# First attention by pairs of heads: scores of two heads in the two 64-row halves of TensorE's array, unmasked queries, both heads' transposes ahead of the values

## The chip, the cores and the metric

The kernel runs on one NeuronCore of a Trainium2 chip. Five engines work side by side and meet only through semaphores: TensorE (PE; matmuls and transposes, with PEld as its weight loads), VectorE (DVE), ScalarE (ACT), GpSimd (POOL) and SyncE (SP, which here issues DMAs). The metric is the device time of one execution in microseconds.

## What is computed

Four layers, each an attention followed by a mixture of experts, on x of 4 sequences x 256 tokens x 128. Only the first attention (`a0` in the code) is touched:

```python
xn = layer_norm(x, g1, b1)            # here x is ctx_1024: 4 x 512 x 128
ln_lat = layer_norm(latents, g2, b2)  # latents: the normed 4 x 256 x 128 tokens
q = ln_lat @ Wq
kv = jnp.concatenate([xn, ln_lat], axis=1) @ Wkv
k, v = jnp.split(kv, 2, axis=-1)
...                                   # 16 heads of 64
weight = jnp.einsum('bhld,bhnd->bhln', q * scale, k * scale)
weight = jnp.where(full_mask[:, None, None, :], weight, neg)
weight = jax.nn.softmax(weight.astype(jnp.float32), axis=-1).astype(q.dtype)
out = jnp.einsum('bhln,bhnd->bhld', weight, v)
...
return out @ Wout
```

So for each sequence and each of 16 heads, 256 queries meet 768 keys, with an inner dimension of 64. All of it is in float32.

## The kernel before

Two sequences (`r` = 0, 1) are resident at a time, and a loop of two turns covers the four. In each turn the phases a0, f0, a1, f1, a2, f2, a3, f3 run, each for r = 0 and then for r = 1, so a0 runs four times in all. The order on every engine is written out by hand, and semaphores (`a0_scores`, `a0_biased`, `a0_exped`, `a0_turned`, `a0_pt_dve`, `a0_pt_act`, `a0_av`, `a0_linv`, `a0_r`, `a0_oT`) carry each step to the next engine. A float32 matmul appears in the profile as two passes of TensorE, a transpose as one.

a0 begins with projections. Keys of two heads share one tile of 128 partitions, `keysT[:, c, :]` (head 2c in partitions 0 to 63, head 2c+1 in 64 to 127). The queries are evicted twice from PSUM, each time multiplied by `rowmask`, which zeroes the partitions of the other head, so that `qm` holds 16 tiles of 128 partitions. Banks 6 and 7 of PSUM alternate as the projections' output, VectorE empties one and ScalarE the other.

Then the work is cut into 32 units `u`: one head, 128 queries. Two units that stand next to each other are the two heads of a chunk `c` at the same query tile. For one unit:

- TensorE, `scores(u)`: two matmuls over 128 partitions (half of them zeros), 512 keys into bank 2*(u%2) and 256 into the bank behind it (lines 615, 616). It waits for `add_bias(u-2)`, which empties these banks.
- VectorE, `add_bias(u)`: reads the scores, adds the mask, takes the row minimum (line 1107).
- ScalarE, `exps(u)`: the exponential with its row sum (line 873).
- TensorE, `turn(u)`: six 128x128 transposes (line 635), three into bank 4, three into bank 5. The first three wait until VectorE has emptied bank 4 of unit u-1, the others until ScalarE has emptied bank 5.
- VectorE and ScalarE, `copy_turned(u)`: bank 4 (line 1116) and bank 5 (line 881) into `probT`.
- TensorE, `av(g)` for two units together: 24 passes in two column tiles of the array, 64 output partitions each (line 662). After each second `av`, `spread_inverses(c)` transposes the inverse sums (line 643), ScalarE copies the output (`copy_out`, line 890), and VectorE multiplies it (`scale_out`, line 1136); the inverses come from `inverse(c)` (lines 1124, 1129).

TensorE's loop has scores(i), turn(i-3), and in every second turn av of the two units five and four back. So between the transposes of two units there are always scores of another unit. VectorE's loop has add_bias(i) and copy_turned(i-3). Into the loops of all engines steps of the next phase are slotted: LayerNorm of the next tokens (`ready_spread`, `ready_normed`, `ready_normed_twice`), their transposes (`turn_x`, `ready_context`), and when the next phase is f0 its router (`route`, `ready_logits`, `ready_weights`). At the end of a0, `begin` issues the first matmuls of the next phase before the output projection.

Of the kernel before, what the change touches and what calls it, by code (L numbers as in the profile page):

```python
# [22 lines left out]
P = 128  # L23
# [16 lines left out]
def build(nc, a, out):  # L40
# [12 lines left out]
    with ExitStack() as ctx:  # L53
# [174 lines left out]
        def since(t, r, name):  # L228
# [6 lines left out]
            if t[0] == "a":  # L235
                nj, nch, units = len(proj_jobs()), HEADS // ATT[t]["hpc"], HEADS * NT
                if t != "a0" and name in ("proj", "ev_act", "ev_dve"):
                    return 8 if name == "ev_dve" else 9
                return {"proj": nj, "ev_dve": (nj + 1) // 2, "ev_act": nj // 2, "qproj": HALF,
                        "qm": HALF, "qm_act": HALF, "scores": units,  # L240
# [261 lines left out]
        def _(pe):  # L502
# [45 lines left out]
            def projections(t, r, part):  # L548
# [6 lines left out]
                for kind, j in proj_order()[:6] if part == 0 else proj_order()[6:]:  # L555
                    if kind == "q":
                        if j >= 2:

                            pe.wait_ge(s[t + ("_qm_act" if j % 2 else "_qm")], since(t, r, "qm") + 2 * (j // 2))
# [30 lines left out]

            def attention(t, r, after):
                nk, hpc, rows = ATT[t]["nk"], ATT[t]["hpc"], ATT[t]["rows"]
                half = nk // P // 2
                if t == "a0":
                    nj = len(proj_jobs())
                    pe.wait_ge(s[t + "_ev_dve"], since(t, r, "ev_dve") + (nj + 1) // 2)
                    pe.wait_ge(s[t + "_ev_act"], since(t, r, "ev_act") + nj // 2)
                U = HEADS * NT

                def scores(u):  # L600
                    h, qt = unit(t, u)

                    if t == "a0":
                        pe.wait_ge(s[t + ("_qm_act" if h // 2 % 2 else "_qm")],
                                   since(t, r, "qm") + 2 * (h // 4) + h % 2 + 1)
                    else:

                        pe.wait_ge(s[t + "_ev_dve"], since(t, r, "ev_dve") + (4 if u == 1 else 2 * (h // 4) + 2))
                        pe.wait_ge(s[t + ("_qm_act" if h % 4 >= 2 else "_qm")],
                                   since(t, r, "qm") + 2 * (h // 4) + h % 2 + 1)  # L610
                    if u >= 2:
                        pe.wait_ge(s[t + "_biased"], since(t, r, "biased") + u - 1)
                    if t == "a0":
# [3 lines left out]
                    else:  # L617
                        m = mm(ps[:, 2 * (u % 2), :], qst_m[:, h, P * qt:P * qt + P], kst[:, h // 4, :],  # L618
                               start=True, stop=True)
                    m.then_inc(s[t + "_scores"], 1)  # L620

                def turn(u):
                    pe.wait_ge(s[t + "_exped"], since(t, r, "exped") + u + 1)
                    if t != "a0" and u == 0:
# [3 lines left out]
                    ago = 1 if t == "a0" else 2  # L628
                    for g in range(2):

                        if u >= ago:
                            pe.wait_ge(s[t + ("_pt_act" if g else "_pt_dve")], since(t, r, "pt_dve") + u - ago + 1)
# [12 lines left out]

                def av(g):

                    (c, qt), units = divmod(g, NT), range(hpc * g, hpc * g + hpc)

                    pe.wait_ge(s[t + "_pt_dve"], since(t, r, "pt_dve") + units[-1] + 1)  # L650
                    pe.wait_ge(s[t + "_pt_act"], since(t, r, "pt_act") + units[-1] + 1)
                    if g == 0:

                        pe.wait_ge(s[t + "_qm"], since(t, r, "qm") + HEADS // 2)
                        pe.wait_ge(s[t + "_qm_act"], since(t, r, "qm_act") + HEADS // 2)
                    if qt == 0 and c >= 1:

                        pe.wait_ge(s[t + "_oT"], since(t, r, "oT") + c)
                    for k in range(nk // P):
# [817 lines left out]
```

## Time and profile before

| | |
|---|---|
| median of 3 runs | 1377.55 us (1376.43 to 1382.34) |
| span of the profiled execution | 1378.7 us |
| mean granted TensorE clock | 0.971 |
| TensorE matmul busy | 1247.2 us |
| VectorE busy | 826.6 us |
| ScalarE busy | 752.5 us |
| HBM over the span | 22 GB/s |

The profiled execution's own time is not listed apart from its span; the span lies inside the range of the three runs. Busy means that the engine had an instruction under way; the ends of matmuls are modelled, so that starts of instructions are the surer numbers on TensorE.

### The profile page before, as it was taken

The numbers are of one execution on the slowest core, as the hardware profiler recorded it, in microseconds if no ns is written. First come the engines' busy times: TensorE is split into PE (matmuls) and PEld (weight loads), VectorE is DVE, ScalarE is ACT, GpSimd is POOL, SyncE is SP. The second block draws the span as 40 slices with busy tenths as digits, with TensorE's granted clock in tenths as the row PEclk, the third lists the DMA queues.
The fourth block names the chain that finished last, engine by engine and source line by source line (L and its number), as shares of the span: only waits on it lengthen the run. The fifth ranks groups of instructions, "written<-read, shape, count | busy, mean of one in ns | idle before, by whom it ended". The sixth has DMA issues, their size and how long they took to land. (4 is left out here: it accounts for less than half of the span.)

```text
span 1378.7 us, 25041 instructions
## 1 busy us (share of the span) xinstructions
PE 1247.2 (90%) x8804; PEld 910.3 (66%) x8804; DVE 826.6 (60%) x2690; ACT 752.5 (55%) x1858; POOL 73.3 (5%) x114
## 2 busy tenths in 40 slices
PE   4999999999997897999959999999989978979988
PEld 1667667796556685556926675777955567955578
DVE  2665465567795534985236654654687954358952
ACT  1545355436795344985415443553377934458953
POOL 2000000000002110000000000000000021100000
PEclk9999999999999899999979999999999988999999
DMA  5300000003000002001030000000030000020010
GB/s 148 114 1 1 1 1 1 2 1 123 2 1 1 1 0 93 1 1 47 5 108 1 1 1 1 1 2 1 1 123 2 1 1 1 1 92 1 1 47 9
DMA packets 36252, 32.52 MB, mean 24 GB/s; under 512 B 6215, under 2 KB 28446, under 8 KB 35998
## 3 DMA queue, kind: packets, MB, share of 16 engines
q1 hardware_dynamic: 36126, 30.88, 7.5%
q8 instruction: 74, 1.21, 0.3%
q14 instruction: 52, 0.43, 0.1%
HBM read 30.35 MB, written 0.52 MB: 22 GB/s over the span
## 5 line engine op out<-in xcount | busy, mean ns | idle before, releaser
L1107 DVE CUSTOM_DVE_ANT_0 prob<-ps,bias 128x512 f32<-128x512 f32 (+1 forms) x384 | 296.6, 776 | 145.0 <-PE ps L616 127.8
L873 ACT ACTIVATE prob<-prob,negmax 128x512 f32<-128x512 f32 (+1 forms) x384 | 307.2, 800 | 27.1 <-DVE negmax L1107 26.4
L635 PE MATMUL ps<-ident,prob 128*128 128x128 f32 x1792 | 268.6, 278 | 26.2 <-DVE probT L1116 10.5
L635 PEld LDWEIGHTS ps<-ident,prob 128*128 128x128 f32 x1792 | 206.1, 141 | 87.1 <-ACT prob L873 32.8
L881 ACT COPY probT<-ps 128x256 f32<-128x256 f32 (+1 forms) x272 | 113.0, 416 | 148.0 <-PE ps L635 147.9
L784 PEld LDWEIGHTS ps<-big,keysT 128*128 128x128 f32 x1184 | 144.6, 192 | 8.2 <-DVE keysT L1347 4.4
L784 PE MATMUL ps<-big,keysT 128*128 128x128 f32 x1184 | 146.4, 275 | 2.8 <-DVE keysT L1347 2.7
L1116 DVE COPY probT<-ps 128x256 f32<-128x256 f32 (+1 forms) x272 | 130.8, 481 | 13.2 <-PE ps L635 12.9
L978 ACT ACTIVATE keysT<-ps,bup_f 128x256 f32<-128x256 f32 x244 | 103.4, 477 | 62.1 <-PE ps L760 61.8
L615 PE MATMUL ps<-keysT,qm 128*128 128x512 f32 x256 | 134.6, 608 | 2.9 <-issue 2.9
L618 PE MATMUL ps<-kst,qst_m 128*128 128x512 f32 x256 | 121.7, 480 | 8.8 <-DVE negmax L1107 7.0
L760 PE MATMUL ps<-xnT,big 128*128 128x256 f32 x448 | 108.2, 387 | 5.0 <-ACT keysT L978 5.0
L1357 DVE SCALAR_TENSOR_TENSOR tok<-ps,comb,tok 128x128 f32<-128x128 f32 x192 | 57.2, 344 | 80.7 <-PE ps L784 78.4
L662 PE MATMUL ps<-probT,vals 128*64 128x128 f32 x1536 | 97.1, 277 | 0.0
L760 PEld LDWEIGHTS ps<-xnT,big 128*128 128x128 f32 x448 | 82.6, 194 | 16.4 <-ACT keysT L978 6.5
L662 PEld LDWEIGHTS ps<-probT,vals 128*64 128x64 f32 x1536 | 82.6, 137 | 10.0 <-issue 10.0
L616 PEld LDWEIGHTS ps<-keysT,qm 128*128 128x128 f32 x256 | 48.6, 190 | 61.2 <-issue 61.2
L618 PEld LDWEIGHTS ps<-kst,qst_m 128*128 128x128 f32 x256 | 48.0, 190 | 45.8 <-issue 36.7
L616 PE MATMUL ps<-keysT,qm 128*128 128x256 f32 x256 | 76.1, 379 | 0.0
L680 PE MATMUL ps<-probT,vals 128*32 128x256 f32 x576 | 71.7, 387 | 4.1 <-DVE probT_more L1116 4.1
L873 ACT ACTIVATION_READ_ACCUMULATOR prob<-prob,negmax 128x1 f32 x384 | 74.9, 195 | 0.0
L680 PE MATMUL ps<-probT_more,vals 128*32 128x256 f32 x448 | 71.6, 394 | 0.0
(179 smaller groups left out, 1547.1 us busy)
## 6 DMA issues: line engine op xcount, KB each, us to landing
big<-in_L_ffn_We_dram SPq DMA_DIRECT2D x4, 1024.0 KB, 7.4
big<-in_L_ffn_W_dram SPq DMA_DIRECT2D x4, 1024.0 KB, 8.3
big<-in_L_ffn_We_dram SPq DMA_DIRECT2D x16, 128.0 KB, 5.6
big<-in_L_ffn_rw_dram SPq DMA_DIRECT2D x2, 1024.0 KB, 5.5
big<-in_L_ffn_sw_dram SPq DMA_DIRECT2D x4, 512.0 KB, 8.7
tok<-in_ctx_dram SPq DMA_DIRECT2D x6, 256.0 KB, 3.1
ctxT<-in_ctxT_dram SPq DMA_DIRECT2D x6, 256.0 KB, 3.8
wkv<-in_L_xattn_Wkv_dram SPq DMA_DIRECT2D x1, 1024.0 KB, 7.6
```

Of the source, the lines that this page charges most:

```text
L615: mm(ps[:, 2 * (u % 2), 0:512], lhsT, kt[:, 0:512], start=True, stop=True)
L616: m = mm(ps[:, 2 * (u % 2) + 1, 0:nk - 512], lhsT, kt[:, 512:nk], start=True, stop=True)
L618: m = mm(ps[:, 2 * (u % 2), :], qst_m[:, h, P * qt:P * qt + P], kst[:, h // 4, :], start=True, stop=True)
L635: m = tr(ps[:, turned_bank(t, u, g), P * k:P * k + P], prob[:, u % 4, P * kk:P * kk + P], ident[:])
L662: m = mm(ps[rows * j:rows * j + rows, 6, P * qt:P * qt + P], vals[:, k, 64 * h:64 * h + 64], probT[:, turned_at(u) + k, :], start=(k == 0) ...
L680: m = mm(ps[rows * j:rows * j + rows, 6, 0:S], vals_pad[:, k, h, :], turned_head(h)[:, k, :], start=(k == 0), stop=(k == CT - 1))
L760: m = mm(ps[:, u % 4, 0:S], w_up[t][:, e, P * c:P * c + P], xnT[:, r, :], start=True, stop=True)
L784: m = mm(ps[:, 4 + n % 2, P * k:P * k + P], hT[:, u % 8 // 2, u % 2, P * k:P * k + P], w, start=(c == 0), stop=(c == nch - 1))
L873: f(p, p, ACT.Exp, bias=negmax[:, u:u + 1], scale=-1.0, accum_out=lsum[:, h, qt:qt + 1]) \
L881: nc.scalar.copy(turned_to(t, u, 1), ps[:, turned_bank(t, u, 1), 0:half * P].rearrange("p (k q) -> p k q", q=P)) \
L1107: v.tensor_tensor_reduce(out=prob[:, u % 4, 0:nk], in0=sc, in1=bias, scale=-scale, scalar=NEVER, op0=ALU.add, op1=ALU.min, accum_out=negma ...
L1116: v.tensor_copy(turned_to(t, u, 0), ps[:, turned_bank(t, u, 0), 0:half * P].rearrange("p (k q) -> p k q", q=P)) \
```

## The change

In a0 alone, the work of the 32 units becomes that of 16 pairs `m`, a pair being units 2m and 2m+1 (two heads, the same 128 queries).

- The queries are evicted once, unmasked: `qm` holds 8 tiles, head 2c in partitions 0 to 63 and head 2c+1 in 64 to 127.
- `scores(m)` makes four matmuls, each over 64 partitions: bank 0 and 2 for the first 512 keys of the two heads, bank 1 and 3 for the other 256. The pair takes all four banks, so it waits until `add_bias` of both units of the pair before is done.
- TensorE's loop has scores(m), turn(2m-2), turn(2m-1), av(m-2). The two heads' transposes stand back to back. They still share banks 4 and 5.
- The slotted steps move to the pair's numbers (m = 4, 6, 7, 8, 9, 12, 13, 15).

The core of the diff:

```diff
+                def scores(m):
+
+                    c, qt = divmod(m, NT)
+                    pe.wait_ge(s["a0_qm_act" if c % 2 else "a0_qm"], since(t, r, "qm") + c // 2 + 1)
+                    if m >= 1:
+                        pe.wait_ge(s["a0_biased"], since(t, r, "biased") + 2 * m)
+                    for bank, lo, hi in ((0, 0, 512), (1, 512, nk)):
+                        for j in range(2):
+                            d = slice(64 * j, 64 * j + 64)
+                            x = mm(ps[:, 2 * j + bank, 0:hi - lo], qm[d, c, P * qt:P * qt + P], keysT[d, c, lo:hi],
+                                   start=True, stop=True)
+                            if bank == 1:
+                                x.then_inc(s["a0_scores"], 1)
+
+                def turn(u):
+                    pe.wait_ge(s["a0_exped"], since(t, r, "exped") + u + 1)
+                    for g in range(2):
+                        if u >= 1:
+                            pe.wait_ge(s["a0_pt_act" if g else "a0_pt_dve"], since(t, r, "pt_dve") + u)
...
+                for m in range(pairs + 2):
+                    if m < pairs:
+                        scores(m)
+                    if 1 <= m <= pairs:
+                        turn(2 * m - 2)
+                    if 1 <= m <= pairs:
+                        turn(2 * m - 1)
+                    if m >= 2:
+                        av(m - 2)
+                    if m == 8:
+                        turn_x(*after)
+                    if m == 12:
+                        route(*after)
+                begin(*after)
...
-                    if t == "a0":
-                        lhsT, kt = qm[:, h, P * qt:P * qt + P], keysT[:, h // 2, :]
-                        mm(ps[:, 2 * (u % 2), 0:512], lhsT, kt[:, 0:512], start=True, stop=True)
-                        m = mm(ps[:, 2 * (u % 2) + 1, 0:nk - 512], lhsT, kt[:, 512:nk], start=True, stop=True)
...
-                                for k in range(2):
-                                    f(qm[:, 2 * j + k, :], ps[:, 7, 0:S], ACT.Copy, scale=rowmask[:, k:k + 1]) \
-                                        .then_inc(s[t + "_qm_act"], 1)
-                        attention(t, r, after)
+                                nc.scalar.copy(qm[:, j, :], ps[:, 7, 0:S]).then_inc(s[t + "_qm_act"], 1)
+                        attention_pairs(r, after)
...
+                for m in range(pairs + 2):
+                    if m == 9:
+                        ready_context(*after)
+                    if m < pairs:
+                        add_bias(2 * m)
+                    if 1 <= m <= pairs:
+                        copy_turned(2 * m - 2)
+                    if m < pairs:
+                        add_bias(2 * m + 1)
+                    if m >= 3 and m % 2:
+                        scale_out((m - 3) // 2)
+                    if 1 <= m <= pairs:
+                        copy_turned(2 * m - 1)
+                    if m >= 2 and m % 2 == 0:
+                        inverse((m - 2) // 2)
+                    if m == 4:
+                        ready_spread(*after)
+                    if m == 6:
+                        ready_normed(*after)
+                    if m == 7:
+                        ready_normed_twice(*after)
+                    if m == 13:
+                        ready_logits(*after)
+                    if m == 15:
+                        ready_weights(*after)
...
-                            for k in range(2):
-                                v.tensor_scalar(qm[:, 2 * j + k, :], ps[:, 6, 0:S], rowmask[:, k:k + 1], None, ALU.mult) \
-                                    .then_inc(s[t + "_qm"], 1)
+                            v.tensor_copy(qm[:, j, :], ps[:, 6, 0:S]).then_inc(s[t + "_qm"], 1)
```

ScalarE's new loop is, for pair m: copy_turned(2m-2), exps(2m), in odd m copy_out((m-3)/2), copy_turned(2m-1), exps(2m+1).

TensorE's rows of the kernel before, in the middle of a0: the two units of one pair and the values behind them (L615 and L616 are scores, L635 transposes, L662 values).

```order
L615 MATMUL ps<-keysT,qm 128x512 [waits a0_biased,a0_qm]
L616 MATMUL ps<-keysT,qm 128x256
L635 MATMUL ps<-ident,prob 128x128 [waits a0_pt_dve,a0_exped]
L635 MATMUL ps<-ident,prob 128x128 x2
L635 MATMUL ps<-ident,prob 128x128 [waits a0_pt_act]
L635 MATMUL ps<-ident,prob 128x128 x2
L615 MATMUL ps<-keysT,qm 128x512 [waits a0_biased,a0_qm]
L616 MATMUL ps<-keysT,qm 128x256
L635 MATMUL ps<-ident,prob 128x128 [waits a0_pt_dve,a0_exped]
L635 MATMUL ps<-ident,prob 128x128 x2
L635 MATMUL ps<-ident,prob 128x128 [waits a0_pt_act]
L635 MATMUL ps<-ident,prob 128x128 x2
```

The same place of the changed kernel (L611 are scores, L623 transposes, L646 values).

```order
L611 MATMUL ps<-keysT,qm 128x512 [waits a0_biased,a0_qm]
L611 MATMUL ps<-keysT,qm 128x512
L611 MATMUL ps<-keysT,qm 128x256 x2
L623 MATMUL ps<-ident,prob 128x128 [waits a0_pt_dve,a0_exped]
L623 MATMUL ps<-ident,prob 128x128 x2
L623 MATMUL ps<-ident,prob 128x128 [waits a0_pt_act]
L623 MATMUL ps<-ident,prob 128x128 x2
L623 MATMUL ps<-ident,prob 128x128 [waits a0_pt_dve,a0_exped]
L623 MATMUL ps<-ident,prob 128x128 x2
L623 MATMUL ps<-ident,prob 128x128 [waits a0_pt_act]
L623 MATMUL ps<-ident,prob 128x128 x2
L646 MATMUL ps<-probT,vals 64x128 [waits a0_oT,a0_pt_act,a0_pt_dve]
```

The second group of transposes no longer has scores in front of it; its first row waits for `a0_pt_dve`, VectorE's copy of the unit just turned.

VectorE's rows of the kernel before, two units in the middle of a0 (L1107 is add_bias, L1116 copy_turned, L1136 scale_out).

```order
L1107 ISA prob,negmax<-ps,bias 128x768 [waits a0_turned,a0_scores]
L1107 ISA negmax 128x1
L1116 COPY probT<-ps 128x384 [waits a0_av,a0_turned]
L1136 TENSOR_TENSOR oT<-o_raw,ps 128x256 [waits a0_o_raw,a0_r]
L1107 ISA prob,negmax<-ps,bias 128x768 [waits a0_turned,a0_scores]
L1107 ISA negmax 128x1
L1116 COPY probT<-ps 128x384 [waits a0_av,a0_turned]
```

VectorE's rows of the changed kernel for an odd and the next even pair (L1194 is add_bias, L1202 copy_turned, L1220 scale_out).

```order
L1194 ISA prob,negmax<-ps,bias 128x768 [waits a0_turned,a0_scores]
L1194 ISA negmax 128x1
L1202 COPY probT<-ps 128x384 [waits a0_av,a0_turned]
L1194 ISA prob,negmax<-ps,bias 128x768 [waits a0_turned,a0_scores]
L1194 ISA negmax 128x1
L1220 TENSOR_TENSOR oT<-o_raw,ps 128x256 [waits a0_o_raw,a0_r]
L1202 COPY probT<-ps 128x384 [waits a0_av,a0_turned]
L1194 ISA prob,negmax<-ps,bias 128x768 [waits a0_turned,a0_scores]
L1194 ISA negmax 128x1
L1202 COPY probT<-ps 128x384 [waits a0_av,a0_turned]
```

VectorE takes add_bias of the first unit before the copy that the second group of transposes waits for; and in an odd pair scale_out stands ahead of the copy of the pair's second unit. Before, scale_out stood behind an add_bias and a copy of the units in flight.

## Rows read from the trace of the kernel before

**Rows 1.** The page, part 1: TensorE busy, share of the span, instructions.

```profile
PE 1247.2 (90%) x8804; PEld 910.3 (66%) x8804; DVE 826.6 (60%) x2690; ACT 752.5 (55%) x1858; POOL 73.3 (5%) x114
```

**Rows 2.** Windows (us; busy and count by engine; granted clock; DMA): two a0 stages, a pause.

```profile
50.27:144.35 94.08, 91.39 (x725) 66.47 (x725) 57.31 (x152) 48.23 (x104) 2.53 (x4) 1.00 0.02 5
174.00:266.18 92.18, 90.80 (x725) 66.63 (x725) 55.54 (x150) 48.13 (x105) 0.93 (x2) 1.00 0.00 1
435.40:439.00 3.60, 1.54 (x8) 1.01 (x6) 1.48 (x7) 3.54 (x5) 0.81 (x1) 1.00 0.00 0
439.00:446.00 7.00, 5.56 (x23) 4.90 (x24) 4.45 (x19) 1.41 (x4) 3.02 (x3) 0.51 0.00 0
```

**Rows 3.** Timeline of TensorE in a0 (start, length, line, shapes, passes).

```profile
63.65 1.13 PE L615 MATMUL ps<-keysT,qm 128*128 128x512 f32 x2
64.62 0.59 PE L616 MATMUL ps<-keysT,qm 128*128 128x256 f32 x2
...
69.21 0.44 PE L643 MATMUL ps<-ident,linv_wide 128*128 128x128 f32 x2
69.48 1.02 PE L615 MATMUL ps<-keysT,qm 128*128 128x512 f32 x2
...
74.93 1.13 PE L615 MATMUL ps<-keysT,qm 128*128 128x512 f32 x2
```

**Rows 4.** Timeline of all engines, end of the first a0 stage.

```profile
134.84 0.59 PE L616 MATMUL ps<-keysT,qm 128*128 128x256 f32 x2
...
135.47 0.96 DVE L1107 CUSTOM_DVE_ANT_0 prob<-ps,bias 128x768 f32<-128x768 f32 x1 [1.69 <-PE ps L616]
...
136.35 0.55 DVE L1116 COPY probT<-ps 128x384 f32<-128x384 f32 x1
...
137.05 0.85 PE L635 MATMUL ps<-ident,prob 128*128 128x128 f32 x6 [0.97 <-DVE probT L1116]
...
137.61 0.56 DVE L1116 COPY probT<-ps 128x384 f32<-128x384 f32 x1 [0.70 <-PE ps L635]
...
137.83 1.53 PE L662 MATMUL ps<-probT,vals 128*64 128x128 f32 x24
...
139.29 0.44 PE L643 MATMUL ps<-ident,linv_wide 128*128 128x128 f32 x2
...
141.58 2.84 PE L662 MATMUL ps<-probT,vals 128*64 128x128 f32 x48
...
144.35 0.44 PE L643 MATMUL ps<-ident,linv_wide 128*128 128x128 f32 x2
...
145.30 0.42 DVE L1136 TENSOR_TENSOR oT<-o_raw,ps 128x256 f32<-128x256 f32 x1 [2.90 <-ACT o_raw L890]
```

**Rows 5.** Timeline of VectorE in the middle of a0.

```profile
62.53 0.55 DVE L1116 COPY probT<-ps 128x384 f32<-128x384 f32 x1
63.00 0.17 DVE L1124 RECIPROCAL linv<-lsum 128x4 f32<-128x4 f32 x1
```

**Rows 6.** Groups by line and form: busy us, mean ns, idle before.

```profile
L560 PE MATMUL ps<-kvT,wq 128*128 128x256 f32 x64 | 19.0, 379 | 0.0
...
L1214 DVE TENSOR_SCALAR qm<-ps,rowmask 128x256 f32<-128x256 f32 x32 | 14.0, 480 | 0.1
```

**Rows 7.** Timeline of TensorE around the slotted transposes of the next tokens.

```profile
94.71 0.60 PE L522 MATMUL ps<-ident,nrm 128*128 128x128 f32 x4
...
96.55 1.02 PE L615 MATMUL ps<-keysT,qm 128*128 128x512 f32 x2
```

**Rows 8.** Timeline of VectorE around the router's steps, r = 1.

```profile
243.33 0.15 DVE L1266 COPY logit<-ps 128x16 f32<-128x16 f32 x1
...
244.54 0.56 DVE L1116 COPY probT<-ps 128x384 f32<-128x384 f32 x1
...
254.58 0.17 DVE L1294 TENSOR_SCALAR rt<-rt 128x16 f32<-128x16 f32 x1
...
256.09 0.56 DVE L1116 COPY probT<-ps 128x384 f32<-128x384 f32 x1
```

More of the change, by code:

```diff
@@ L589, in stacked_projections, with attention_pairs, spread_inverses, av @@
                 m.then_inc(s[t + "_proj"], 1)
+            def attention_pairs(r, after):
+                t = "a0"
+                nk, hpc, rows = ATT[t]["nk"], ATT[t]["hpc"], ATT[t]["rows"]
+                half, nch = nk // P // 2, HEADS // hpc
+                pairs = nch * NT
+                nj = len(proj_jobs())
+                pe.wait_ge(s["a0_ev_dve"], since(t, r, "ev_dve") + (nj + 1) // 2)
+                pe.wait_ge(s["a0_ev_act"], since(t, r, "ev_act") + nj // 2)
+                def scores(m):
[15 more added lines that the diff above has]
+                            pe.wait_ge(s["a0_pt_act" if g else "a0_pt_dve"], since(t, r, "pt_dve") + u)
+                        for k in range(half):
+                            kk = g * half + k
+                            x = tr(ps[:, 4 + g, P * k:P * k + P], prob[:, u % 4, P * kk:P * kk + P], ident[:])
+                        x.then_inc(s["a0_turned"], 1)
+                def spread_inverses(c):
+                    pe.wait_ge(s["a0_linv"], since(t, r, "linv") + c + 1)
+                    for q in range(NT):
+                        x = tr(ps[:, 6, S + P * q:S + P * q + P], linv_wide[:, c % 2, q, :], ident[:])
+                    x.then_inc(s["a0_r"], 1)
+                def av(m):
+                    c, qt = divmod(m, NT)
+                    pe.wait_ge(s["a0_pt_dve"], since(t, r, "pt_dve") + 2 * m + 2)
+                    pe.wait_ge(s["a0_pt_act"], since(t, r, "pt_act") + 2 * m + 2)
+                    if m == 0:
+                        pe.wait_ge(s["a0_qm"], since(t, r, "qm") + HALF // 2)
+                        pe.wait_ge(s["a0_qm_act"], since(t, r, "qm_act") + HALF // 2)
+                    if qt == 0 and c >= 1:
+                        pe.wait_ge(s["a0_oT"], since(t, r, "oT") + c)
+                    for k in range(nk // P):
+                        for j in range(2):
+                            h = hpc * c + j
+                            x = mm(ps[rows * j:rows * j + rows, 6, P * qt:P * qt + P], vals[:, k, 64 * h:64 * h + 64],
+                                   probT[:, turned_at(2 * m + j) + k, :], start=(k == 0), stop=(k == nk // P - 1))
+                    x.then_inc(s["a0_av"], 1)
+                    if qt == NT - 1:
+                        spread_inverses(c)
+                for m in range(pairs + 2):
[12 more added lines that the diff above has]
+                begin(*after)
+                pe.wait_ge(s["a0_oT"], since(t, r, "oT") + nch)
+                for qt in range(NT):
+                    for c in range(nch):
+                        x = mm(ps[:, 6, P * qt:P * qt + P], oT[:, c, P * qt:P * qt + P], wo0[:, c, :],
+                               start=(c == 0), stop=(c == nch - 1))
+                    x.then_inc(s["a0_y"], 1)
@@ L644, in spread_inverses @@
                     m.then_inc(s[t + "_r"], 1)
[L646 to L659, printed above, removed]
-                        for j, u in enumerate(units):
-                            h = hpc * c + j
-                            m = mm(ps[rows * j:rows * j + rows, 6, P * qt:P * qt + P], vals[:, k, 64 * h:64 * h + 64],
-                                   probT[:, turned_at(u) + k, :], start=(k == 0), stop=(k == nk // P - 1))
-                    m.then_inc(s[t + "_av"], 1)
-                    if qt == NT - 1:
-                        spread_inverses(c)
                 def av_both(c, key_tiles):
@@ L1146, in attention @@
                         add_bias(i)
[L1147 removed]
+                    if i % 8 in (1, 3) and i < 24:
                         stacked_queries(t, r, 4 * (i // 8 + 1) + i % 8 // 2)
@@ L1162, in attention @@
                         copy_turned(i - 3)
[L1164 to L1170 removed]
+                for k in range(NT):
+                    if t == "a3" and k == 0:
+                        dve.wait_ge(s["bo3"], 1)
+                    ins = v.tensor_tensor(X[:, r, k, :], X[:, r, k, :], (bo3_all if t == "a3" else bo[t])[:], ALU.add)
+                link(ins)
                 if after[0] == t:
```

138 lines of the change are left out of this document (100 added, 38 removed).

## The prediction, made before the changed kernel was run

> **What bounds the kernel now.** I read the page first: TensorE has matmuls under way in 90% of the span [rows 1]. The change touches a0 alone, so next come the windows of the a0 stage, from the first scores to the last transposed inverses: 94.08 us for r = 0 and 92.18 us for r = 1, TensorE busy over 97% and VectorE 60% of them, at the full clock of 2.4 GHz [rows 2]. The other turn of the loop repeats both, so the change works on 373 us of the span. Then the timeline of TensorE inside the stage. Two pairs, that is four units and one set of inverses, take 63.65 to 74.93, 11.28 us [rows 3]. TensorE is the bound there: it goes from scores to transposes to values without a stop, since scores of a later unit always cover the way of the last one through VectorE. Last I looked for the one place where this cover is missing, the end of the stage, because the change takes the cover away everywhere. There TensorE turns one unit, stands 0.97 us until VectorE has copied bank 4, and then turns the next [rows 4].
>
> **The unmasked queries: nothing.** They save VectorE 16 of its 32 evictions of 0.48 us, and ScalarE as many [rows 6]. TensorE never waited for them: the queries' matmuls have no idle time before them [rows 6], and it is TensorE that sets the pace of the projections. If that cover were gone, the 8 us of VectorE over four stages would be the most to be had. The keys and values around them are evicted as before.
>
> **What the pair of scores costs.** No row shows two row halves at work. The nearest is the pair of column halves in the values: a block of 24 passes of 128 columns takes 1.46 us (137.83 to 139.29), two blocks in a row 2.77 us (141.58 to 144.35), so a block without a change of the array's shape takes 1.31 [rows 4], 0.109 us for two passes, while transposes of the same width need 0.78 us for six passes (137.05 to 137.83, a change of shape with it) [rows 4]. The column halves overlap fully. I take the same for row halves: the pair's scores take what one unit's took. From the first pass to bank 1's passes that is 0.97 us behind a change of shape [rows 3]. The upper bound is no overlap: 0.86 us more (0.97 less the first load, about 0.1). A lower bound would be half-length passes; the 64-column passes show none.
>
> A change of shape costs 1.46 - 1.31 = 0.15 us [rows 4]. The old pair had two; the new one has three, and in odd pairs four, since the inverses and the scores now differ. I take 0.1 for the added gap, as the load behind it is in the 0.97.
>
> The Trainium skill (TensorEngine Tiling (Array Packing), Theoretical Speedup) gives up to 2x for a contraction of 64. By that rule alone, 64 pairs would save one unit's scores of 1.29 us each, and the sum would be 1295 us. The row with the 0.97 us stop speaks against this; so does the same page under PSUM Bottleneck, which says that once TensorE is faster the copies out of PSUM may become the bound.
>
> **The new loop, step by step** (time from the pair's first score pass):
> - 0.97: bank 1's passes start; 0.63 later (134.84 to 135.47) VectorE starts add_bias of the first unit: 1.60.
> - Turn(2m-2) runs meanwhile, from about 1.5 to 2.2. Its copy on VectorE stands behind add_bias. In the row of the same sequence add_bias starts at 135.47, the copy at 136.35, and TensorE starts the next unit's transposes at 137.05: 1.58 later, at 3.18. TensorE has stood some 1.0 us.
> - Transposes 0.78 (to 137.83): 3.96. Values 1.46 (to 139.29): 5.42 [all rows 4]. The next scores wait for add_bias of the second unit, done near 4.0, so they start at once.
> - Odd pairs add the inverses, 0.27 (69.21 to 69.48) [rows 3], and the gap of 0.1: 5.79.
>
> Two pairs: 5.42 + 5.79 = 11.21 us, against 11.28. So nearly all that the scores save (1.29 a pair) is given back: 1.0 as the stop, the rest as changes of shape. The loop now runs through VectorE, though VectorE is far from busy.
>
> In odd pairs VectorE's copy of the second unit waits behind scale_out, which starts 0.95 us behind the inverses (144.35 to 145.30): 5.42 + 0.95 = 6.37, the copy at 6.71, VectorE free at 7.18 (a copy blocks 0.47, 62.53 to 63.00) [rows 4, 5]. The next add_bias is due at 5.79 + 1.60 = 7.39. VectorE has only 0.2 us to spare there.
>
> **Fill and drain.** Both units of pair 0 must be through add_bias before scores(1): 1.60 + 0.88 + 0.97 + 0.15 = 3.60 (0.88 is 135.47 to 136.35, 0.15 from the end of the copy, 136.90, to 137.05). Pair 1: 3.60 + 1.60 + 0.88 + 0.47 + 0.97 + 0.15 = 7.67. Then pairs 2 to 15. Drain, from the start of pair 15: its second copy ends at 7.26, turn(30) at 7.41; its copy starts 0.56 later (137.05 to 137.61) and takes 0.56, so turn(31) at 8.68; values 0.78 later, 9.46; two blocks, 2.77: 12.23 [rows 4]. The stage: 7.67 + 7 x 11.21 - 5.79 + 12.23 = 92.6 us.
>
> **What is slotted in.** r = 0: the transposes of the next tokens 1.84 (94.71 to 96.55) [rows 7] and a gap of 0.1; for the LayerNorm steps on VectorE, which find 0.2 us of slack at m = 7, I allow 0.5. Stage 95.0, +0.9. r = 1: ready_logits, 1.21 us (243.33 to 244.54), stands behind an odd pair with 0.2 to spare: 1.0. ready_weights, 1.51 us (254.58 to 256.09), holds up the copy of unit 30: VectorE free at 7.18 + 1.51 = 8.69, needed at 7.97: 0.7 [rows 8]. Two transposes and the router's matmuls, an allowance of 0.8. Stage 95.1, +2.9. Before, these steps lay under TensorE's work.
>
> **Sum:** 2 x (0.9 + 2.9) = +7.6 us. The terms come from one execution with a span of 1378.7 us, which lies within the runs; I add them to the median: 1377.55 + 7.6 = **1385.2 us**, +0.55%. About 0.5%, 6.9 us, is what a measurement of this kernel can tell from no change: below 1370.7 is faster, above 1384.4 slower. It is a close call, as 0.1 us in a pair is 6.4 us in the sum.
>
> **Rivals.**
> - *The halves don't overlap (the change doesn't do what it says).* Then 0.86 us more per pair, on the loop: 64 x 0.86 = 55, 1440 us. For it: no row shows row halves. Against: the column halves. Chance 0.09.
> - *A new shape costs more than the old ones:* loads of both halves one behind the other (0.1), or a longer gap. 0.1 to 0.2 a pair: 1392 to 1398. Chance 0.12.
> - *The other side: a pass over 64 rows is half as long.* Then bank 1's passes start 0.43 earlier, and all that follows: 64 x 0.43 = 28, 1358 us; it decides from 0.23 a pair on (the 14.5 us to 1370.7). Against: 64-column passes are no shorter [rows 4]. Chance 0.06.
> - *The stop is hidden.* The copy would have to be done 1.0 us earlier, which VectorE's order forbids: 1385 - 64 = 1321, the skill's side. Chance 0.02.
> - *The clock falls.* TensorE now pauses 1.0 us in every pair. In this trace the granted clock went to 0.51 (1.2 GHz) after a stretch with TensorE busy 1.54 of 3.60 us [rows 2]. In the new loop it is busy some 4.5 of 5.6 us. If it fell, the 3.8 us of TensorE on the loop would double: 4 x 16 x 3.8 = 243, up to 1630. The skill (TensorE: Matmul & The Clock Gate, Part 1) says that idling brings the throttle back; it doesn't change the sum. Chance 0.03.
>
> **How the numbers follow.** The forecast has 0.68, its own range 1376 to 1395, of which 0.38 lies above 1384.4 and 0.30 within 0.5%. Slower: 0.38 + 0.09 + 0.12 + 0.03 = 0.62. Same: 0.30. Faster: 0.06 + 0.02 = 0.08. The range 1368 to 1400 leaves out the serial halves, the clock, the hidden stop and the half-length passes, 0.20 together.
>
> **What would show it.** Right: a0 windows near 95 us each; score passes of the two heads starting within hundredths of a us; TensorE idle 1.0 us before the second group of transposes in each pair, released by VectorE's copy; two pairs in 11.2 us; projections unchanged. Wrong: a stage of 109 us (serial), of 88 us (short passes), a granted clock under 1.00 in a0, or a stop before the scores, released by add_bias or scale_out, which my loop doesn't have.

## The result and the profile after

The changed kernel takes 1391.64 us (median of 4 runs, 1387.70 to 1393.37), the kernel before 1377.62 us beside it (4 runs, 1376.43 to 1382.34). The ratio is 1.0095, with a 95% interval of 1.0072 to 1.0118: slower by 0.95%, 14.0 us, where +7.6 us was forecast. The time lies in the range of 1368 to 1400.

The page of the changed kernel, part 1 (beside [rows 1]):

```profile
PE 1192.9 (86%) x8804; PEld 861.5 (62%) x8804; DVE 815.1 (59%) x2674; ACT 742.8 (54%) x1842; POOL 73.5 (5%) x114
```

TensorE is busy for 54 us less than before [rows 1], and the kernel takes 14 us longer. In this execution, whose span is 1385.9 us against 1378.7, TensorE is idle for 61.5 us more (span less busy time, 193.0 against 131.5 us). Parts of the same page by group, where the columns are busy us, mean ns of one, idle before it and its releaser, tell where:

```profile
L623 PE MATMUL ps<-ident,prob 128*128 128x128 f32 x768 | 111.7, 282 | 58.6 <-DVE probT L1202 57.2
...
L611 PE MATMUL ps<-keysT,qm 64*128 64x512 f32 (+1 forms) x512 | 100.8, 512 | 10.9 <-DVE negmax L1194 8.0
```

58.6 us of idle time stand ahead of the transposes, 57.2 of them ended by VectorE's copy of the last unit's transposes. The other 8.0 us, ahead of the scores, are the fills, the starts of the four stages, where scores(1) waits for add_bias.

The windows of the four a0 stages, first scores to last transposed inverses, and the projections between the first two. The columns are those of [rows 2]:

```profile
48.44:143.09 94.65, 77.54 (x725) 54.39 (x725) 56.21 (x152) 47.65 (x104) 2.54 (x4) 1.00 0.04 10
172.74:270.32 97.58, 80.73 (x724) 56.69 (x725) 54.47 (x150) 47.45 (x105) 0.94 (x2) 0.97 0.00 1
737.53:833.80 96.27, 79.16 (x724) 55.88 (x724) 56.22 (x152) 47.62 (x104) 2.54 (x4) 0.98 0.01 1
863.46:960.02 96.56, 79.05 (x724) 55.95 (x725) 54.47 (x150) 47.56 (x105) 0.94 (x2) 0.98 0.01 1
...
143.09:172.74 29.65, 28.35 (x109) 17.45 (x107) 11.46 (x22) 9.22 (x19) 0.00 (x0) 1.00 0.00 1
```

Two things are to be seen. Every stage is longer than its like of before (94.08 and 92.18 [rows 2]; the other turn's two are the same to 0.01 us), and three of the four were not at the full clock, where before all had 1.00. The first one, at 1.00, is the only one that shows the change alone: 94.65 us. The four sum to 385.1 us. Before they sum to 372.5, so a0 grew by 12.5 us. The profiled spans differ by less (1385.9 against 1378.7 us), since the rest of the kernel, which the change doesn't touch, was 5.3 us shorter in this execution: 1.8 of them lie ahead of the first scores, 3.3 behind the last a0 stage, where the mean granted clock was 0.98 against 0.96. The projections between two stages, which now evict the queries once, take 29.65 us; the same stretch of before, 144.35 to 174.00, took 29.65 us too [rows 2].

The timeline of the changed kernel in the middle of a0, an odd pair from 61.39 and an even one from 67.17 (beside [rows 3]):

```profile
61.39 1.56 PE L611 MATMUL ps<-keysT,qm 64*128 64x512 f32 x8
...
62.88 0.87 PE L623 MATMUL ps<-ident,prob 128*128 128x128 f32 x6
62.98 0.96 DVE L1194 CUSTOM_DVE_ANT_0 prob<-ps,bias 128x768 f32<-128x768 f32 x1 [2.15 <-PE ps L611]
...
63.87 0.55 DVE L1202 COPY probT<-ps 128x384 f32<-128x384 f32 x1
...
64.56 0.85 PE L623 MATMUL ps<-ident,prob 128*128 128x128 f32 x6 [0.81 <-DVE probT L1202]
...
67.17 1.56 PE L611 MATMUL ps<-keysT,qm 64*128 64x512 f32 x8
...
68.76 0.96 DVE L1194 CUSTOM_DVE_ANT_0 prob<-ps,bias 128x768 f32<-128x768 f32 x1
...
70.34 0.84 PE L623 MATMUL ps<-ident,prob 128*128 128x128 f32 x6 [0.71 <-DVE probT L1202]
...
71.12 1.53 PE L646 MATMUL ps<-probT,vals 128*64 128x128 f32 x24
...
72.58 1.56 PE L611 MATMUL ps<-keysT,qm 64*128 64x512 f32 x8
```

Read it as a chain. The eight score passes are over after 1.49 us (61.39 to 62.88). TensorE turns the first unit, then stands for 0.81 us, because VectorE does add_bias (62.98) before the copy (63.87) that frees bank 4, and goes on at 64.56. Two pairs take 61.39 to 72.58, 11.19 us, where it was 11.28 [rows 3].

### The profile page after: what moved, and what is told of

The parts are those of the page before. It is cut to its first block and busy times, and to the rows that moved or that the text cites. A ratio compares the mean times of both kernels' runs of the same rounds, so it can differ in the third digit from the quotient of the medians.

```text
span 1385.9 us, 24949 instructions
## 1 busy us (share of the span) xinstructions
PE 1192.9 (86%) x8804; PEld 861.5 (62%) x8804; DVE 815.1 (59%) x2674; ACT 742.8 (54%) x1842; POOL 73.5 (5%) x114
## 5 line engine op out<-in xcount | busy, mean ns | idle before, releaser
L963 ACT ACTIVATE prob<-prob,negmax 128x512 f32<-128x512 f32 x256 | 186.9, 730 | 13.4 <-DVE negmax L1269 12.9
L1269 DVE CUSTOM_DVE_ANT_0 prob<-ps,bias 128x512 f32<-128x512 f32 x256 | 174.0, 684 | 17.0 <-PE ps L687 15.7
L703 PE MATMUL ps<-ident,prob 128*128 128x128 f32 x1024 | 163.3, 281 | 20.1 <-DVE probT_more L1278 5.5
L1194 DVE CUSTOM_DVE_ANT_0 prob<-ps,bias 128x768 f32<-128x768 f32 x128 | 121.6, 952 | 76.6 <-PE ps L611 74.1
L623 PE MATMUL ps<-ident,prob 128*128 128x128 f32 x768 | 111.7, 282 | 58.6 <-DVE probT L1202 57.2
L703 PEld LDWEIGHTS ps<-ident,prob 128*128 128x128 f32 x1024 | 114.0, 141 | 68.1 <-ACT prob L963 33.9
L623 PEld LDWEIGHTS ps<-ident,prob 128*128 128x128 f32 x768 | 83.3, 143 | 94.2 <-issue 93.0
L920 ACT ACTIVATE prob<-prob,negmax 128x768 f32<-128x768 f32 x128 | 120.3, 940 | 11.9 <-DVE negmax L1194 11.9
L927 ACT COPY probT<-ps 128x384 f32<-128x384 f32 x128 | 61.5, 480 | 107.8 <-PE ps L623 106.8
L611 PE MATMUL ps<-keysT,qm 64*128 64x512 f32 (+1 forms) x512 | 100.8, 512 | 10.9 <-DVE negmax L1194 8.0
L1516 DVE SCALAR_TENSOR_TENSOR tok<-ps,comb,tok 128x128 f32<-128x128 f32 x192 | 57.2, 344 | 78.7 <-PE ps L827 76.5
L646 PE MATMUL ps<-probT,vals 128*64 128x128 f32 x1536 | 100.5, 283 | 0.0
L646 PEld LDWEIGHTS ps<-probT,vals 128*64 128x64 f32 x1536 | 86.0, 141 | 10.5 <-issue 10.5
L611 PEld LDWEIGHTS ps<-keysT,qm 64*128 64x128 f32 x512 | 45.4, 187 | 54.6 <-issue 48.5
```

The costliest lines, as they stand in the source:

```text
L611: x = mm(ps[:, 2 * j + bank, 0:hi - lo], qm[d, c, P * qt:P * qt + P], keysT[d, c, lo:hi], start=True, stop=True)
L623: x = tr(ps[:, 4 + g, P * k:P * k + P], prob[:, u % 4, P * kk:P * kk + P], ident[:])
L646: x = mm(ps[rows * j:rows * j + rows, 6, P * qt:P * qt + P], vals[:, k, 64 * h:64 * h + 64], probT[:, turned_at(2 * m + j) + k, :], start= ...
L703: m = tr(ps[:, turned_bank(t, u, g), P * k:P * k + P], prob[:, u % 4, P * kk:P * kk + P], ident[:])
L920: f(p, p, ACT.Exp, bias=negmax[:, u:u + 1], scale=-1.0, accum_out=lsum[:, h, qt:qt + 1]) \
L963: f(p, p, ACT.Exp, bias=negmax[:, u:u + 1], scale=-1.0, accum_out=lsum[:, h, qt:qt + 1]) \
```

## The experiments

Two theories stood after the result. **The order theory**: the saved score passes are given back as a stop inside each pair, because the two heads' transposes share banks and nothing stands between them. Its rival, **the array theory**: 64-row score passes, or the changes of the array's shape around them, cost more than expected, and the stop only hides it. A third question was what makes three of the stages 96 to 98 us long, where the first takes 94.65.

### 1. VectorE's copy ahead of add_bias

```diff
                 for m in range(pairs + 2):
...
-                    if m < pairs:
-                        add_bias(2 * m)
                     if 1 <= m <= pairs:
                         copy_turned(2 * m - 2)
+                    if m < pairs:
+                        add_bias(2 * m)
                     if m < pairs:
                         add_bias(2 * m + 1)
```

> The changed kernel with one edit in VectorE's loop: copy_turned(2m-2) stands ahead of add_bias(2m). Theory A (TensorE stops between the two heads' transposes because VectorE's copy of bank 4 waits behind add_bias): the copy starts 0.56 us behind the first transposes, 2.05 from the pair's start, the second transposes at 2.75 instead of 3.17. Even pairs about 5.0 to 5.1 us, odd ones 5.4 (now 5.41 and 5.78); 14 pairs x 4 stages x 0.36 = 20 us less, 1366 to 1372 us. Rival B (TensorE itself sets the pace: changes of the array's shape, weight loads of two halves): the periods stay at 5.4 and 5.8, no change of time. Rival C: the time moves only because the granted clock falls less often.

Measured 1365.51 us (4 runs, 1364.04 to 1367.18) against 1376.32 for the kernel before: ratio 0.992 (0.9901 to 0.9939). Against the changed kernel's ratio of 1.0091 (experiment 8) that is 0.017 of 1377 us, 24 us less. The timeline of an even pair:

```profile
69.55 0.85 PE L623 MATMUL ps<-ident,prob 128*128 128x128 f32 x6
70.11 0.56 DVE L1202 COPY probT<-ps 128x384 f32<-128x384 f32 x1 [0.70 <-PE ps L623]
...
70.81 0.85 PE L623 MATMUL ps<-ident,prob 128*128 128x128 f32 x6 [0.41 <-DVE probT L1202]
```

With the copy in front of add_bias it starts as soon as bank 4 is full, and the stop shrinks from 0.71 to 0.41 us. Even pairs take 5.11 us and odd ones 5.39, about as expected; the time is just below the expected range. Rival C, the clock, explains the smaller part: this profile has one fall of the clock in a0, but the first stage, at 1.00 here as in the changed kernel, went from 94.65 to 90.36 us. Swapping two calls of VectorE, an engine that is busy 59% of the span, turns the change from a loss into a gain of 0.8%. The order theory stands; the array theory has nothing to say to this.

### 2. Values between the two transposes

```diff
                     if 1 <= m <= pairs:
                         turn(2 * m - 2)
-                    if 1 <= m <= pairs:
-                        turn(2 * m - 1)
                     if m >= 2:
                         av(m - 2)
+                    if 1 <= m <= pairs:
+                        turn(2 * m - 1)
```

> The changed kernel with one edit in TensorE's loop: av(m-2) stands between turn(2m-2) and turn(2m-1), so the values' 1.46 us cover VectorE's copy; one change of the array's shape more in even pairs. Theory A: no stop is left; even pairs 4.5 us (1.49 + 0.78 + 1.46 + 0.8), odd 4.8, a mean of 4.7 against 5.6: 14 x 4 x 0.94 = 53 us less, 1330 to 1340 us, well under the kernel before, and no fall of the clock in the first attention. Rival B (TensorE's own work and shape changes set the pace): 0.1 us more a pair, 6 us more. Rival D (VectorE's or ScalarE's sum of work is the next bound): VectorE has about 3.3 us of work in a pair, ScalarE 3.1, so neither should bind above 4.5.

Measured 1331.19 us (4 runs, 1328.36 to 1333.88): ratio 0.9679 (0.9659 to 0.9699). It beats both kernels. TensorE's timeline, an odd and an even pair:

```profile
61.53 1.56 PE L611 MATMUL ps<-keysT,qm 64*128 64x512 f32 x8
63.02 0.88 PE L623 MATMUL ps<-ident,prob 128*128 128x128 f32 x6
63.83 1.53 PE L646 MATMUL ps<-probT,vals 128*64 128x128 f32 x24
65.29 0.44 PE L630 MATMUL ps<-ident,linv_wide 128*128 128x128 f32 x2
65.57 0.82 PE L623 MATMUL ps<-ident,prob 128*128 128x128 f32 x6
66.31 1.56 PE L611 MATMUL ps<-keysT,qm 64*128 64x512 f32 x8
...
70.88 0.70 PE L611 MATMUL ps<-keysT,qm 64*128 64x512 f32 x2
```

No row has an idle bracket. The 1.46 us of values now cover VectorE's way, and two pairs take 9.35 us (61.53 to 70.88) instead of 11.19. That is 0.92 us a pair. TensorE's blocks are those of the changed kernel; what is gone is the stop. From the start of the first unit's transposes to the next block TensorE took 1.68 and 1.55 us and now takes 0.81 and 0.80, which is 1.62 of the 1.84 us saved in two pairs. In ratios it is 1.0091 less 0.9679, 57 us, about as much as the 57.2 us of idle time that the page of the changed kernel put down to VectorE's copy. One part of the expectation missed: the fourth stage has a fall of the clock all the same, in its fill (its mean is 0.98).

### 3 and 6. The same two orders with 128-row scores

What do the halves bring by themselves? e3_full_rows is the changed kernel, and e6_between_full_rows the kernel of experiment 2, with the queries masked as before (two evictions of each) and the four score matmuls over 128 rows:

```diff
-                            d = slice(64 * j, 64 * j + 64)
-                            x = mm(ps[:, 2 * j + bank, 0:hi - lo], qm[d, c, P * qt:P * qt + P], keysT[d, c, lo:hi],
+                            x = mm(ps[:, 2 * j + bank, 0:hi - lo], qm[:, 2 * c + j, P * qt:P * qt + P], keysT[:, c, lo:hi],
```

> The changed kernel with the scores undone: queries masked and evicted twice, each head's scores over all 128 rows, so no two heads' passes side by side; order of pairs kept. If the row halves overlap fully in the changed kernel: scores of a pair take 2.6 us instead of 1.3, with 0.86 of it on the loop through VectorE: pairs of 6.3 and 6.6 us, 64 x 0.86 = 55 us more, about 1445 us. If they overlapped only in part, the difference is smaller. It prices the order alone: order of pairs without the halves against the kernel before.

> Values between the two heads' transposes (as in the run that did this alone), but scores over all 128 rows of masked queries, one head after the other: the order without the halves. If the gain of that run came from the row halves and the order only let it through: scores cost 1.29 us more and two changes of shape fall away; even pairs 5.5, odd 5.8, the mean that of the kernel before, so 1372 to 1385 us against 1376. If the order itself is worth something, it is faster than the kernel before.

e3_full_rows: 1429.74 us (4 runs, 1428.03 to 1440.02), ratio 1.0414 (1.0371 to 1.0456). e6_between_full_rows: 1391.21 us (4 runs, 1387.80 to 1392.08) against 1378.05 for the kernel before, ratio 1.0089 (1.0063 to 1.0115). TensorE's timeline of e3_full_rows:

```profile
70.00 2.75 PE L610 MATMUL ps<-keysT,qm 128*128 128x512 f32 x8
72.58 0.82 PE L622 MATMUL ps<-ident,prob 128*128 128x128 f32 x6
73.93 0.85 PE L622 MATMUL ps<-ident,prob 128*128 128x128 f32 x6 [0.54 <-DVE probT L1203]
```

Eight passes over 128 rows take 2.58 us (70.00 to 72.58), eight in halves 1.49 us. In the changed kernel's order the halves bring 1.0414 - 1.0091 = 0.032 of 1377 us, 44 us (the second ratio is that of experiment 8); in the order of experiment 2 they bring 1.0089 - 0.9679 = 0.041, 56 us. So the forecast that the halves overlap fully holds, and the array theory falls: the halves are the good part of the change.

I had expected 55 us and 1445 us for e3_full_rows, and it is less. Its pairs take 6.17 and 6.55 us, 0.76 and 0.77 more than in the changed kernel and not 0.86, and none of its a0 stages has a fall of the clock, where experiment 8 has four. The stop is there without the halves too, 0.54 us (the last row above): it comes with the order, and the shorter scores only lengthen it.

For e6_between_full_rows I had expected 1372 to 1385 us, no slower than before to speak of. It missed. TensorE's timeline shows why:

```profile
50.32 2.82 PE L610 MATMUL ps<-keysT,qm 128*128 128x512 f32 x8 [0.72 <-issue]
54.74 2.82 PE L610 MATMUL ps<-keysT,qm 128*128 128x512 f32 x8 [1.60 <-DVE negmax L1195]
...
65.20 2.75 PE L610 MATMUL ps<-keysT,qm 128*128 128x512 f32 x8
...
76.42 2.75 PE L610 MATMUL ps<-keysT,qm 128*128 128x512 f32 x8
...
146.53 0.44 PE L629 MATMUL ps<-ident,linv_wide 128*128 128x128 f32 x2
```

The loop is as expected: two pairs in 11.22 us (65.20 to 76.42), against 11.28 before. But the stage starts with 4.42 us (50.32 to 54.74) in which the second pair's scores wait until both units of the first are out of their banks, TensorE idle for 1.60 of them. The first three pairs take 14.88 us (50.32 to 65.20), where the first six units took 9.88 before; the later pairs give back 0.9 and the drain, the end of the stage from the last pair's scores on, 2.0. So the whole stage takes 96.21 us (50.32 to 146.53) against 94.08 [rows 2]. Cutting the work into pairs has a price at the start of a stage, and the periods of the loop don't show it. So the new order alone brings nothing, the halves alone in the old order cost (experiment 4), and together they bring 3%.

### 4. Half rows in the old order of units

The kernel before, with unmasked queries and its scores over the 64 rows of one head at a time, never both:

```diff
-                        lhsT, kt = qm[:, h, P * qt:P * qt + P], keysT[:, h // 2, :]
+                        d = slice(64 * (h % 2), 64 * (h % 2) + 64)
+                        lhsT, kt = qm[d, h // 2, P * qt:P * qt + P], keysT[d, h // 2, :]
```

> The kernel before with the scores' matmuls over 64 rows of unmasked queries, one head at a time, in the old order of units: halves are used but never two at once. Theory A: a 64-row pass is as long as a 128-row one; three more changes of the array's shape for two units, 0.1 to 0.2 us each: 64 x 0.3 to 0.6 = 19 to 38 us more, 1397 to 1415 us. Rival (64-row passes are half as long): 1.29 us of scores become 0.65 in each unit, and the time falls by tens of us. It prices one change of shape in and out of row halves by itself.

Measured 1412.44 us (4 runs, 1408.17 to 1423.11), ratio 1.0275 (1.022 to 1.0329). TensorE's timeline of two units with their values:

```profile
69.50 1.12 PE L617 MATMUL ps<-keysT,qm 64*128 64x512 f32 x2
70.47 0.59 PE L618 MATMUL ps<-keysT,qm 64*128 64x256 f32 x2
...
71.79 1.12 PE L617 MATMUL ps<-keysT,qm 64*128 64x512 f32 x2
...
75.54 0.69 PE L617 MATMUL ps<-keysT,qm 64*128 64x512 f32 x1
```

Bank 1's passes start 0.97 us behind the first, as with 128 rows behind a change of shape [rows 3]: a pass over 64 rows is as long as one over 128, and the rival of half-length passes is gone. The two units with their values take 6.04 us (69.50 to 75.54), where the kernel before took 5.45 (69.48 to 74.93 [rows 3]). A unit without values takes 2.29 us (69.50 to 71.79), beside 1.95 before, and I take the 0.34 as one change of shape to 64 rows and one back: an estimate of 0.17 us each, where the forecast had 0.15. The time is within the 1397 to 1415 us expected. The run had one thing that I can't place, told at the end.

### 5 and 8. The clock in the drain

e8_same_again is the changed kernel, unchanged, run again.

> The changed kernel once more, unchanged, for its profile and for the mean granted clock of each run: if the falls of the clock in the first-attention stages are a matter of each execution, this profile shows them at other places or in another number, periods of 5.41 and 5.78 us stay to 0.01, and the slower runs have the lower mean clock.

1390.36 us (6 runs, 1389.28 to 1391.90), ratio 1.0091 (1.0072 to 1.0109), so the first result stands. Its a0 stages take 96.28, 96.58, 96.29 and 96.58 us; the loop's periods are those of the first profile to 0.01 us. The last part of the expectation isn't borne out: the run of 1391.16 us, the second slowest, has the highest mean clock, 0.973. Windows at the end of its first stage (a stretch of the loop, then the drain in two parts), and TensorE's timeline of the drain:

```profile
133.00:137.00 4.00, 3.20 (x34) 2.26 (x32) 2.31 (x5) 1.41 (x3) 0.00 (x0) 1.00 0.02 4
137.60:141.20 3.60, 1.64 (x14) 1.09 (x11) 1.45 (x3) 2.15 (x5) 0.00 (x0) 1.00 0.00 0
141.20:144.60 3.40, 3.40 (x28) 3.07 (x28) 1.01 (x4) 0.48 (x1) 0.00 (x0) 0.50 0.00 0
```

```profile
139.73 0.84 PE L623 MATMUL ps<-ident,prob 128*128 128x128 f32 x6 [1.55 <-DVE probT L1202]
140.99 1.35 PE L623 MATMUL ps<-ident,prob 128*128 128x128 f32 x6 [0.42 <-DVE probT L1202]
142.27 3.95 PE L646 MATMUL ps<-probT,vals 128*64 128x128 f32 x48
```

In the loop (133 to 137) TensorE is busy 3.20 of 4.00 us, stops and all, and keeps 2.4 GHz. In the drain it waits 1.55 us for VectorE, turns unit 30, waits 0.42, and is busy 1.64 of 3.60 us. Then the granted clock is 0.50, 1.2 GHz, for 3.4 us. The last transposes take 1.35 instead of 0.84 and the values 3.95 instead of 2.84: 1.6 us. All four drains of this execution had such a fall. In the first profile three drains and one fill had it, and the drain of the first stage, with the same instructions and the same stops, had not:

```profile
138.28 0.84 PE L623 MATMUL ps<-ident,prob 128*128 128x128 f32 x6 [1.55 <-DVE probT L1202]
139.54 0.85 PE L623 MATMUL ps<-ident,prob 128*128 128x128 f32 x6 [0.41 <-DVE probT L1202]
140.32 2.84 PE L646 MATMUL ps<-probT,vals 128*64 128x128 f32 x48
```

The Trainium skill (TensorE: Matmul & The Clock Gate, Part 1) says that idling lets the throttle come back. The seven drains with a fall agree with it, 0.50 behind a stretch with such stops; the eighth stayed at 1.00.

e5_filled tests it by giving TensorE something to do: transposes of the identity into a bank that nobody reads, 16 before scores(1), 2 before scores(2), 12 before turn(30), and 5 in the stops of seven pairs and of the drain. Ahead of the 16 and of the 12 TensorE also waits until nobody needs bank 7 any more; the trace shows no stop there.

```diff
+                def fill(n):
+                    for _ in range(n):
+                        tr(ps[:, 7, 0:P], ident[:], ident[:])
...
                     if 1 <= m <= pairs:
                         turn(2 * m - 2)
+                    if 2 <= m <= 8 or m == pairs:
+                        fill(5)
                     if 1 <= m <= pairs:
                         turn(2 * m - 1)
```

> The changed kernel with TensorE kept at work where it stands: 128x128 transposes of the identity into the unused bank 7, whose output nobody reads: 16 ahead of scores(1), 2 ahead of scores(2), 12 ahead of turn(30), 5 between the two heads' transposes in pairs 2 to 8 and at the drain. 5 of them are 0.55 us and fit into the stop of 0.7 to 0.8 us. Theory E (the 4 to 6 us that the four stages took beyond the forecast are falls of the granted clock, brought on by TensorE's stops in the fill and the drain): no fall in the four first-attention stages, each 94.5 to 95.5 us, the whole near 1386 us instead of 1391.6. Rival F (the falls have nothing to do with the stops): as many falls as before, time as before or slightly above.

Measured 1386.23 us (10 runs, 1382.59 to 1392.81), ratio 1.0055 (1.0041 to 1.0070). Windows of its first, second and fourth a0 stage, and TensorE's timeline in the drain of the first:

```profile
50.76:145.58 94.82, 85.13 (x795) 61.94 (x795) 56.22 (x152) 47.61 (x104) 2.54 (x4) 1.00 0.02 5
175.22:271.95 96.73, 86.76 (x795) 63.45 (x795) 54.53 (x150) 47.52 (x105) 0.93 (x2) 0.98 0.00 1
...
865.33:960.45 95.12, 85.15 (x795) 62.02 (x795) 54.46 (x150) 47.52 (x105) 0.93 (x2) 1.00 0.01 1
```

```profile
139.05 1.47 PE L654 MATMUL ps<-ident 128*128 128x128 f32 x12
140.76 0.84 PE L623 MATMUL ps<-ident,prob 128*128 128x128 f32 x6 [0.24 <-DVE probT L1220]
```

More work for TensorE, 70 transposes a stage, makes the kernel 4 us faster (1390.36 to 1386.23; the two intervals of the ratio just part), and none of the four filled drains had a fall, where seven of the eight in the two profiles without filler had: the stages are back at 94.8 and 95.1. The rest of the kernel moves by more than that from one execution to the next (1009.6 us in this profile, 1003.7 in that of experiment 8), so the stages are the surer evidence. The expectation had no fall at all, and one is left, in the second stage. It too stands behind a long stop, in a pair without filler that the router's step on VectorE holds up:

```profile
255.17 1.31 PE L623 MATMUL ps<-ident,prob 128*128 128x128 f32 x6 [1.74 <-DVE probT L1220]
```

It costs that stage the 1.6 us of its 96.73. The stages without a fall are close to what the forecast had put down: 95.0 and 95.1.

### 7. The router's steps in even pairs

For r = 1 the forecast had VectorE's router steps on the path, 1.0 us for ready_logits and 0.7 us for ready_weights, since they stand where VectorE has 0.2 us to spare. In this kernel ready_router and ready_logits move from m = 13 to 14 and ready_weights from 15 to 16.

```diff
-                    if m == 13:
+                    if m == 14:
                         ready_logits(*after)
-                    if m == 15:
+                    if m == 16:
                         ready_weights(*after)
```

> The changed kernel with the router's steps moved from odd to even pairs: ready_logits and ready_router from m = 13 to 14, ready_weights from 15 to 16. Theory: an odd pair leaves VectorE 0.2 us to spare, an even one about 2, so ready_logits (1.2 us) no longer shows and ready_weights no longer holds up the copy of unit 30. In the stage with r = 1 the period of 6.44 us goes to 5.4, the drain is 0.7 shorter; 1.7 us in each of two stages, 3.4 us in all, to be read in the trace rather than in the median. Rival (VectorE isn't what these steps delay): the periods shift but their sum stays.

Measured 1385.68 us (5 runs, 1383.78 to 1390.07), ratio 1.0060 (1.0038 to 1.0083), 4.7 us below the changed kernel, though the two intervals of the ratio overlap, so the stages have to show it. The window of its first r = 1 stage (the second has the same 93.32 us), and VectorE's timeline behind ready_logits:

```profile
176.07:269.39 93.32, 77.44 (x725) 54.52 (x725) 54.45 (x150) 47.42 (x105) 0.93 (x2) 1.00 0.01 1
```

```profile
257.45 0.17 DVE L1444 TENSOR_TENSOR rt<-cut,logit 128x16 f32<-128x16 f32 x1
...
258.77 0.96 DVE L1194 CUSTOM_DVE_ANT_0 prob<-ps,bias 128x768 f32<-128x768 f32 x1 [1.14 <-PE ps L611]
```

Behind the even pair VectorE is through with the router's step and still waits 1.14 us for the scores. The stages are 93.32 us, at the full clock, against 96.58: 3.3 less. 1.6 of it is the fall that didn't come. The other 1.7 are the forecast's 1.0 and 0.7: the period of pair 14 goes from 6.44 to 5.41 us, the rest is in the drain. The same code on the same engine costs 1.0 us in an odd pair and nothing in an even one.

## Why the prediction was right in its mechanism and short in its size

- **TensorE bounds the loop, and the change moves the bound to the way through VectorE.** Right, step by step. Forecast and measured, from a pair's first score pass (67.17 in the timeline above): add_bias at 1.60 and 1.59; second transposes at 3.18 and 3.17; values at 3.96 and 3.95; next scores at 5.42 and 5.41; the odd pair 5.79 and 5.78 (61.39 to 67.17). These came from the one place of the kernel before where the cover was missing already, the end of the stage [rows 4].
- **The stop.** "TensorE has stood some 1.0 us" was 0.7 to 0.8 us, as the six transposes lie a little later than I had them; the release of it was right. Experiments 1 and 2 show that it is the cause.
- **The halves overlap fully.** Right: the two heads' passes start 6 to 7 ns apart, 1.49 us for a pair, 2.58 without halves (experiment 3). The serial rival (0.09) and the half-length passes (0.06) fell with experiments 3 and 4. The rival of a dearer shape asked for 1392 to 1398 us, and 1391.64 lies at its edge, but by chance: it needed 0.1 to 0.2 us more in each pair, and the pairs are as forecast to 0.01.
- **Changes of shape, 0.15 each.** About 0.17, an estimate (experiment 4).
- **Unmasked queries: nothing.** The projections take 29.65 us before and after.
- **Fill, drain and what is slotted in.** The drain was 12.20 us, forecast 12.23. Without a fall of the clock the r = 0 stage is 94.65 us (forecast 95.0); the r = 1 stage is 96.58 less a fall of 1.6, so 95.0, and 95.12 in experiment 5 (forecast 95.1). 2 x (0.6 + 2.8) = 6.8 us, where the sum had 7.6.
- **The clock.** This is the term that was mis-sized: the sum had nothing for it. A granted clock under 1.00 in a0 stood on the prediction's own list of what would show it wrong, and three of the four stages have it. The rival read: "In the new loop it is busy some 4.5 of 5.6 us. If it fell, ... up to 1630", chance 0.03. I looked only for a fall in the loop, and in the two profiles of the changed kernel none came there. But the drain in the forecast's own steps has TensorE idle from 5.79 to 7.41 and again for 0.49 us before 8.68 (measured 1.55 and 0.42), as bare as the stretch that [rows 2] shows ahead of a fall (busy 1.54 of 3.60 us, and here 1.64 of 3.60). A fall in a drain costs 1.6 us, in four stages up to 6.5. For the execution of experiment 8 that is 6.8 + 6.5 = 13.3 us, and its a0 stages grew by 13.2. For the first one, with three drains and a fill that cost 1.0 (pair 1 takes 5.01 us and not 4.02), it is 6.8 + 5.8 = 12.6, and they grew by 12.5. The medians grew by 14.0 and 12.3. I treated the clock as a rival that either holds everywhere or nowhere, and it was a term of the sum, nearly as large as all the others together.

**What stays open.** What decides whether a given drain has the fall: the first profile has one drain without it, with the same instructions as the others; in experiment 7 both r = 1 drains are without it, and their second stop is 0.41 us where in experiment 8 it is 1.13, but the r = 0 drains fell with 0.42. And no run gave the two heads' transposes banks of their own, which would be another way to take VectorE's copy out of the pair.

## What to carry to other kernels

Packing two small matmuls into the array's halves made TensorE faster, but the order that came with it put two dependent steps back to back and took the cover from the hand-over between them (the stop is 0.54 us with 128-row scores, 0.7 to 0.8 with the halves). When you regroup work, look at what stands between a step and the one that waits for its eviction, and put independent work there: here the same change with the values between the two transposes gives 1331.19 us, 3.2% below the kernel before, where back to back it costs 0.95%. Price the fill and the drain of a coarser loop by themselves, with the clock that a bare drain may cost, and put slotted work where the engine has slack in that iteration, not where it had slack in the old one.

## What was not expected of the hardware

- A stop of 0.7 to 0.8 us in every pair of the loop went with a clock of 1.00 there in both profiles of the changed kernel, while the drain's stops (TensorE busy for 1.64 of 3.60 us in one of them) were followed by 3.4 us at half the clock in seven drains of eight.
- Transposes of the identity, whose output nobody reads, went with a clock of 1.00 in every drain of experiment 5.
- e4_units_half_rows had a fall that I can't explain. The windows ahead of it and in it, in its fourth a0 stage:

```profile
870.00:881.00 11.00, 9.17 (x34) 5.02 (x33) 4.56 (x10) 4.60 (x10) 0.00 (x0) 1.00 0.00 0
881.30:898.40 17.10, 17.10 (x61) 10.48 (x60) 6.40 (x17) 6.64 (x14) 0.00 (x0) 0.50 0.00 1
```

TensorE was busy 9.17 of the 11 us ahead of it, and ran at 1.2 GHz for 17.1 us. The a0 stages of that profile take 101.13, 99.87, 101.13 and 107.87 us. The three without a fall are 7.05, 7.69 and 7.05 us longer than before, which makes some 29 us for four; the fall adds 8.0. The ratio stands for 38 us, so 29 of them are there without any fall, and whether the other runs had such a fall isn't known. No run was made to find its cause.
